# Another program order on GpSimd, TensorE and ScalarE, and immediate biases, in a windowed top-k attention block

### What does this kernel compute?

```python
h = layernorm(x) * (1 + ca) + sa                        # x: (2, 2048, 128)
q = relu(h @ enc_q); v = relu(h @ enc_v)                # per head, 8 heads of 16
m = softplus(base + 0.1 * mlp(mean(q) + ...))           # metric, per batch and head
# for every token: the 64 tokens before it (itself among them)
dist = sqrt(((k_window - q)**2 * m).sum(-1) + 1e-8)
topd, loc = top_k(-dist, 32)                            # the nearest 32 of the 64
infl = exp(-topd); infl /= infl.sum() + 1e-8
context = einsum(infl, v[top_idx])
gate = norm(q) > 0.2
context += gate * 0.1 * (q / norm(q)) @ (U[h] @ V[h])
x = x + ga * ((q * context) @ decoder)
h = layernorm(x) * (1 + cb) + sb
x = x + gb * (real(ifft(fft(h) @ w)) + bias)
```

### Which lines change?

GpSimd's, ScalarE's and TensorE's bodies do the same operations in another order, GpSimd's first expansion of tile 1 moves from ahead of the loop into it, and the constant biases of activations are written as immediates, so that the tile `eps` and the wait for it fall away. VectorE's body stays. The diff, without the declarations of `eps` and its semaphore:

```diff
@@ -432,19 +430,19 @@
 
             def body(i, e):
                 weigh(2 * i - 1, 1 - e, 1)
+                expand(i + 1, 1 - e, 0)
                 distance(2 * i, 0)
                 expand(i + 1, 1 - e, 1)
                 if isinstance(i, int) and i == 0:
                     for w in range(AHEAD, B * UNITS):
                         squares(w)
+                if e == 1:
+                    hebbian(i - 1)
+                weigh(2 * i, e, 0)
+                distance(2 * i + 1, 1)
                 refined(i - 1)
-                weigh(2 * i, e, 0)
                 scaled(i - 1)
-                distance(2 * i + 1, 1)
                 gated(i - 1, 1 - e)
-                if e == 0:
-                    hebbian(i)
-                expand(i + 2, e, 0)
 
             for w in range(AHEAD):
                 squares(w)
@@ -452,7 +450,6 @@
             pool.wait_ge(cleared, 3)
             expand(0, 0, 0)
             expand(0, 0, 1)
-            expand(1, 1, 0)
             run(pool, body)
 
         @block.scalar
...
@@ -481,7 +478,7 @@
 
                 tiles = slice(w * UT, (w + 1) * UT)
                 act.wait_ge(stats1_ready, w + 1)
-                then(a.activation(lnv1[:, tiles], mv1[:, tiles, 1], ACT.Ln, bias=eps[:, 0:1]))
+                then(a.activation(lnv1[:, tiles], mv1[:, tiles, 1], ACT.Ln, bias=1e-5))
                 a.activation(rstd1[:, tiles], lnv1[:, tiles], ACT.Exp, scale=-0.5).then_inc(rstd1_ready, 1)
 
             def modulated(w):
@@ -516,7 +513,6 @@
                 a.activation(met[:, 3, b:b + 1], met[:, 2, b:b + 1], ACT.Ln, bias=1.0).then_inc(softplus_ready, 1)
 
 
-            act.wait_ge(eps_ready, 1)
             rstd_unit(0)
             rstd_unit(1)
             act.wait_ge(mod_ready, 1)
@@ -541,7 +537,7 @@
 
                 if known(n, 2 * PAIRS):
                     need(act, dist2_ready, n + 1)
-                    a.activation(Y[:, u], Y[:, u], ACT.Ln, bias=eps[:, 1:2]).then_inc(chain, 1)
+                    a.activation(Y[:, u], Y[:, u], ACT.Ln, bias=1e-8).then_inc(chain, 1)
 
             def distance(n, u):
@@ -579,19 +575,19 @@
                 if known(k, PAIRS):
                     need(act, context_ready, k + 1)
                     need(act, newton_step, 5 * k - 1)
-                    a.activation(LD[:], pD, ACT.Ln, bias=eps[:, 1:2]).then_inc(lnden_ready, 1)
+                    a.activation(LD[:], pD, ACT.Ln, bias=1e-8).then_inc(lnden_ready, 1)
                     a.activation(CN[:], pC, ACT.Copy).then_inc(cn_ready, 1)
                     need(act, lnden_ready, k + 1)
                     a.activation(RD[:], LD[:], ACT.Exp, scale=-1.0).then_inc(rden_ready, 1)
-                    a.activation(DEN[:], pD, ACT.Identity, bias=eps[:, 1:2]).then_inc(den_ready, 1)
+                    a.activation(DEN[:], pD, ACT.Identity, bias=1e-8).then_inc(den_ready, 1)
 
             def query_norm(k):
 
                 if known(k, PAIRS):
                     need(act, norms_ready, k // 2 + 1)
                     need(act, heb_ready, k // 2)
-                    a.activation(LQ[:], pN, ACT.Ln, bias=eps[:, 2:3]).then_inc(lnq_ready, 1)
-                    a.activation(above[:], pN, ACT.Sign, bias=eps[:, 3:4]).then_inc(above_ready, 1)
+                    a.activation(LQ[:], pN, ACT.Ln, bias=1e-18).then_inc(lnq_ready, 1)
+                    a.activation(above[:], pN, ACT.Sign, bias=-0.04).then_inc(above_ready, 1)
                     a.activation(QH[:], pH, ACT.Copy, scale=0.1).then_inc(qh_copied, 1)
 
             def query_gate(k):
@@ -616,7 +612,7 @@
             def ln_spread(k):
                 if known(k, PAIRS):
                     need(act, spread2_ready, k + 1)
-                    a.activation(lnv2[:], spread2[:], ACT.Ln, bias=eps[:, 0:1], scale=1.0 / D).then_inc(lnv2_ready, 1)
+                    a.activation(lnv2[:], spread2[:], ACT.Ln, bias=1e-5, scale=1.0 / D).then_inc(lnv2_ready, 1)
 
             def rstd(k):
                 if known(k, PAIRS):
@@ -656,33 +652,33 @@
 
             def body(i, e):
                 scores(2 * i + 1, 1)
+                residual(i - 2)
                 centre(i - 2)
                 spread(i - 2)
+                ln_spread(i - 2)
                 weights_t(i - 1, 1)
-                ln_spread(i - 2)
+                rstd(i - 2)
                 ln_distance(2 * i, 0)
-                rstd(i - 2)
+                shift(i - 2)
                 distance(2 * i, 0)
-                shift(i - 2)
+                normed(i - 2)
                 influence(2 * i, 0)
-                normed(i - 2)
                 denominator(i - 1)
+                modulate(i - 2)
                 if isinstance(i, int) and i == 0:
                     hidden(1)
                     softplus(1)
                 scores(2 * i + 2, 0)
+                result(i - 2)
                 if e == 0:
                     query_norm(i)
                     values(i)
-                modulate(i - 2)
                 weights_t(i, 0)
+                ln_distance(2 * i + 1, 1)
                 if e == 0:
                     query_gate(i)
-                ln_distance(2 * i + 1, 1)
-                result(i - 2)
                 distance(2 * i + 1, 1)
                 influence(2 * i + 1, 1)
-                residual(i - 1)
 
             act.wait_ge(cleared, 2)
             run(act, body)
@@ -698,9 +694,6 @@
                 ins.then_inc(dve_step, 1)
                 dve.wait_ge(dve_step, steps[0])
 
-            for c, e in enumerate((1e-5, 1e-8, 1e-18, -0.04)):
-                last = v.memset(eps[:, c:c + 1], e)
-            last.then_inc(eps_ready, 1)
 
             def moments1(w):
@@ -1053,23 +1046,23 @@
                              stop=True).then_inc(y_ready, 1)
 
             def body(i, e):
+                weights_t(2 * i - 1, 1 - e, 1)
+                context(i - 1)
+                normed_t(i - 2)
                 scores(i + 1, 1 - e, 0)
                 if isinstance(i, int) and i == 0:
                     hidden(1)
                     metric(1)
                     pe.wait_ge(q_ready, B * UNITS)
                     pe.wait_ge(setup_done, 1)
-                weights_t(2 * i - 1, 1 - e, 1)
-                context(i - 1)
-                normed_t(i - 2)
+                feed_forward(i - 2)
                 if e == 0:
                     norms(i)
                     values(i)
-                scores(i + 1, 1 - e, 1)
-                feed_forward(i - 2)
                 if isinstance(i, int) and i == 0:
                     pe.wait_ge(softplus_ready, 2)
                 weights_t(2 * i, e, 0)
+                scores(i + 1, 1 - e, 1)
                 attention(i - 1)
 
             scores(0, 0, 1)
```

More of the change, by code:

```diff
@@ L119, in build @@
         bb = sb("bb", [P, 2])
-        eps = sb("eps", [P, 4])
         HM2 = sb("HM2", [P, B, NH])
@@ L184, in build @@
         dve_step = sem("dve_step")
-        eps_ready = sem("eps_ready")
         silu_exp_ready = sem("silu_exp_ready")
```

### What does the profiler show before the change?

How to read it: one execution, slowest core, us unless ns; L and a number is a source line. 1 busy time by engine, 2 the same in 40 slices (tenths; PEclk the granted TensorE clock), 3 DMA queues, 4 the chain that set the end, 5 groups by cost and what they waited for, 6 DMA issues and landing times.

```text
span 484.2 us, 19276 instructions
## 1 busy us (share of the span) xinstructions
PE 344.9 (71%) x6074; PEld 235.3 (49%) x6074; DVE 372.7 (77%) x3213; ACT 295.9 (61%) x969; POOL 269.8 (56%) x437
## 2 busy tenths in 40 slices
PE   3948677688767686766877776867686777768664
PEld 2524445465545454444654444545555544445553
DVE  5979978786988769797858879687969688796920
ACT  2656357665765566676657565666757575656853
POOL 2336465645645667566455567675656555676532
PEclk9967668975987779799778698797969786987955
DMA  8110101010010202010100202020101002020000
GB/s 269 31 69 3 68 4 48 35 41 33 19 60 5 73 5 73 5 46 33 41 33 5 73 5 73 5 73 5 50 23 46 33 5 73 5 73 7 7 7 12
DMA packets 20947, 19.07 MB, mean 39 GB/s; under 512 B 1984, under 2 KB 20544, under 8 KB 20928
## 3 DMA queue, kind: packets, MB, share of 16 engines
q1 hardware_dynamic: 20352, 17.31, 10.6%
q10 hardware_dynamic: 576, 1.52, 0.9%
HBM read 3.62 MB, written 2.10 MB: 12 GB/s over the span
## 4 chain that ended last, share of the span: by engine, by line
PE 39%; issue 27%; POOL 18%; ACT 9%; DVE 3%; DMA 2%; POOLq 2%; SPq 0%; ACTq 0%
POOL A L371 6%; PE bank L951 6%; PE bank L957 6%; PE bank L996 5%; PE bank L988 3%; POOL W L391 3%; PE bank L1027 3%; PE bank L952 2%; PE bank L1009 2%; PE bank L1050 2%; POOL Y L379 2%; DMA X<-x 2%; PE bank L1028 2%; PE bank L1017 2%; PE bank L972 2%
## 5 line engine op out<-in xcount | busy, mean ns | idle before, releaser
L838 DVE MATCH_REPLACE8 R<-top,R 128x67 f32<-128x67 f32 x768 | 154.7, 214 | 0.0
L574 ACT ACTIVATE WT<-bank 128x512 f32<-128x512 f32 x64 | 38.2, 597 | 137.3 <-PE bank L996 137.3
L835 DVE MAX8 top<-R 128x8 f32<-128x67 f32 x768 | 117.2, 216 | 0.0
L835 DVE MAX8 first<-S 128x8 f32<-128x67 f32 x256 | 39.7, 218 | 83.0 <-POOL W L391 75.3
L397 POOL TENSOR_TENSOR ND<-DEN,RD 128x128 f32<-128x128 f32 x32 | 14.6, 458 | 140.8 <-ACT DEN L586 140.8
L951 PE MATMUL bank<-KN,CO 128*32 128x268 f32 x512 | 54.5, 506 | 28.7 <-POOL A L371 20.1
L371 POOL TENSOR_TENSOR A<-Q,HM 128x512 f32 (+1 forms) x64 | 68.6, 1073 | 10.6 <-PE bank L957 6.9
L838 DVE MATCH_VALUE_LOAD R<-top,R 128x8 f32 x768 | 61.3, 80 | 0.0
L957 PE MATMUL bank<-KQ,A 128*32 128x67 f32 x2048 | 55.4, 266 | 0.0
L996 PE MATMUL bank<-CO,W 128*128 128x128 f32 x256 | 50.3, 330 | 6.1 <-POOL W L391 6.1
L1035 PE MATMUL bank<-X,CO 128*128 (+1 forms) x64 | 16.3, 339 | 49.8 <-ACT OUT L649 49.8
(11 more groups left out here) (127 smaller groups left out, 749.2 us busy)
## 6 DMA issues: line engine op xcount, KB each, us to landing
KQ<-Q SPq DMA_DIRECT2D x32, 160.0 KB, 2.1
KN<-QM SPq DMA_DIRECT2D x32, 160.0 KB, 2.1
HV<-HT SPq DMA_DIRECT2D x16, 160.0 KB, 2.1
X<-x SPq DMA_DIRECT2D x8, 256.0 KB, 7.7
out<-OUT SPq DMA_DIRECT2D x32, 64.0 KB, 1.5
CO<-consts ACTq DMA_DIRECT2D x1, 537.5 KB, 6.8
WE<-weights ACTq DMA_DIRECT2D x1, 449.0 KB, 4.4
WE<-weights ACTq DMA_DIRECT2D x1, 433.5 KB, 7.6
```

Of the source, the lines that this page charges most:

```text
L574: a.activation(WT[:, :, u].rearrange("p k g h t -> p k (g h t)"), pW[u], ACT.Copy, scale=1.0 / TAKEN).then_inc(wt_copied, 1)
L835: v.max(found[:, k], src[:, u, k]).then_inc(top8_found, 1)
L838: v.match_replace(R[:, u, k], found[:, k], src[:, u, k], TAKEN).then_inc(marked, 1)
```

### What were the times without the change?

| | |
|---|---|
| time, median of 3 | 488.34 us (486.49 to 497.57) |
| profiled execution, its own time | 486.06 us |
| span of its profile | 484.2 us |
| granted TensorE clock, mean | 0.804 |
| busy: PE (matmul) / PEld (weight load) | 344.9 us (71%) / 235.3 us (49%) |
| busy: DVE (VectorE) | 372.7 us (77%) |
| busy: ACT (ScalarE) | 295.9 us (61%) |
| busy: POOL (GpSimd) | 269.8 us (56%) |
| chain that ended last | PE 39%; issue 27%; POOL 18%; ACT 9%; DVE 3% |

### What happened to the run time?

The kernel now needs 12.5% less time.

| | before | after |
|---|---|---|
| time, median | 487.41 us (486.35 to 497.57, 4 runs) | 426.44 us (425.85 to 426.45, 4 runs) |
| ratio after / before | | 0.875, 95% interval 0.873 to 0.878 |
| span of the profile | 484.2 us | 424.6 us |
| mean granted TensorE clock | 0.804 | 0.851 |

The changed kernel takes 12.5% less time. Some executions of the kernel before were granted less clock and took about 2% longer (here the 497.57 us); all ratios leave these out. The spans differ by 59.6 us, 1.9 us for each of 31 tiles.

What follows compares the result with a forecast made beforehand. The prediction took TensorE's 9.7 us of work plus about 2 us of waits as the limit, 11.7 us a tile against 13.1; over 31 tiles some 46 us less, 442 us. It predicted 440 us, between 418 and 468.

Steps and rivals of the forecast that it cites:

- The step that was to free VectorE: GpSimd in the tile loop: `refined` moves behind `weigh(2i)` and `distance(2i+1)`, taking the 59.0 us wait off VectorE's path.
- the engine that was to bound the changed kernel: TensorE in the tile loop: 9.7 us of work and about 2 us of waits, 11.7 us a tile.
- VectorE waits for W, and it is the floor.: Tile loop: without the waits a tile takes VectorE's 10.25 us plus some 0.5 us, 10.8 us; 417 us in all.
- A denser TensorE might be granted less clock.: TensorE in the loop: at clock 0.65 a tile takes 13.8 us, 510 us in all; slower was given 0.05.
- Immediate biases are worth nothing.: ScalarE's activations: immediate biases put at zero gain, since they change no operation's size and ScalarE has idle time.

### Why the prediction named the gain but not its cause

**The main cause of the measured outcome** is that TensorE's and ScalarE's new orders fit each other: the transposes of W no longer queue behind the scores of the next tile, and the feed-forward stands ahead of the query products on both engines, so neither holds up the other. With those two orders alone the kernel took 442.7 us (ratio 0.909, 0.904 to 0.913). With the scores moved behind the transposes alone it took 475.8 us (ratio 0.976): the way from W(2i-1), the weights of a tile's second group, to the division by DEN got 1.45 us shorter, but 1.05 us came back further on, where TensorE waited for the feed-forward's H. With the feed-forward moved ahead of the query products on both engines as well, it took 445.1 us (0.913). That second move was not run without the first. The rest, down to 426.4 us, is brought by either of two smaller parts nearly alone: immediates added to the two orders give 430.8 us, GpSimd's order added to them gives 426.4 us. They don't add up, because VectorE is the limit from there on.

That the forecast of 440 us came so near is in part luck. The step that was to free VectorE was worth 3.0%, and the engine that was to bound the changed kernel did not. The time of a tile was taken as 13.1 us before and 11.7 us after, where it was 13.4 and 11.4 us: a gain of 46 us was forecast, and 61 us came.

- *VectorE waits for W, and it is the floor.* Right. The term was too low. The prediction took 10.25 us of work a tile and 0.5 us between groups, 10.8 us, and 417 us in all if every wait went. VectorE's work is 10.6 us (317.37 us in 29.8 tiles) and the gaps are 0.4 us a group, so the floor is 11.4 us, and the kernel stands on it. Two errors made the term low by 0.6 us: tiles were counted as 13 in 170 us, where VectorE's 1201 instructions are 12.5 tiles, and the gap was put in once a tile, where there are two.
- *The wait of 59.0 us for DEN goes off VectorE's path because `refined` moves behind `weigh(2i)`.* This is the step that failed. With that move alone the kernel took 470.3 us, 3.0% faster; GpSimd's wait for DEN (51.9 us in 150) became a wait for Y (34.0 us in 150). With GpSimd's old order put back in the changed kernel it took 430.8 us: GpSimd waited 31.4 us in 150 for DEN, and VectorE in the same stretch not once for W. The wait named in the profile was the last link of a ring (W of a tile's second group, its transposes, WT, DEN, `refined`, W of the next tile's first group). Its long part lay upstream: ScalarE idle 55.6 us in 170 for the transposes, after the change 1.5 us in 156. The prediction gave the new orders of TensorE and ScalarE no gain of their own, only less work queued ahead of TensorE's waits.
- *TensorE adds about 2 us of waits to 9.7 us of work, 11.7 us a tile, and holds the gain at 46 us.* TensorE did not bound the changed kernel: the chain that ended last is 80% VectorE and 7% TensorE, and VectorE has no wait in the loop but 0.4 us between its groups. The 2 us match the measured waits for WT, W and XN (9.6, 15.5 and 1.9 us over 13.7 tiles, 2.0 us a tile), but part of that match is luck, since the wait for W contains GpSimd's own wait for VectorE. The work was mis-sized: 9.0 us a tile (123.01 us over 13.7 tiles) at a granted clock of 0.89, where before it was 10.1 us (125.74 us over 12.5 tiles) at 0.82. So the median came out 14 us under the 440 predicted.
- *A denser TensorE might be granted less clock.* The opposite happened: the mean rose from 0.80 to 0.85. In one turn of the kernel before, TensorE was busy 0.71 us of 3.2 at 0.94 and was then granted 0.50 over the next 5.3 us, its lower level of 1.2 GHz, just where the transposes and the context stand (start and end us, length, busy us of PE, PEld, DVE, ACT and POOL, granted clock, DMA share, GB/s):

```profile
295.00:298.20 3.20, 0.71 (x4) 0.52 (x4) 3.20 (x31) 3.02 (x12) 2.58 (x4) 0.94 0.09 26
298.20:303.50 5.30, 4.59 (x74) 2.87 (x78) 4.67 (x43) 1.98 (x8) 2.23 (x3) 0.50 0.17 62
```

  The Trainium skill, "TensorE: Matmul & The Clock Gate", section "What's actually happening", says that the default state is throttled and activity releases it. The trace agrees in this stretch and in the means of the two kernels (0.80 before, 0.85 after). The changed kernel still drops: from 264 to 266 us, where its context runs, it was granted 0.50. How much of the gain is the higher clock was not separated, but it is not what decides: the scores moved alone had a mean clock of 0.86 and took 475.8 us, and with the feed-forward moved as well it was 0.83 and 445.1 us.
- *Immediate biases are worth nothing.* Right for the whole change: 426.4 us with them and 426.4 us without. Wrong as a statement on the operation. Each pointer costs 91 ns (507 to 416 ns), and where VectorE was not yet the limit, immediates alone took the kernel from 485.7 to 474.0 us, 2.4% (interval 1.9 to 2.9%); the shorter activations on the way from the transposes to DEN account for 0.18 us a tile of some 0.4, and the rest is open. The Trainium skill, "ScalarE: Activation LUTs", section "What ACT_TABLE_LOAD costs", gives about 93 ns for a pointer operand, and the trace agrees.

### What carries over to other kernels?

When a profile shows one engine waiting for another, follow the wait upstream until it reaches an engine that is busy with something the waiter doesn't need; moving only the last link lets the wait come back one link further (51.9 us for DEN in 150 us became 34.0 us for Y). Measure the whole ring and not one part of it: a move that made one part 1.45 us shorter made another 1.05 us longer. Judge the orders of two engines as a pair: here TensorE's scores alone were worth 2.4% and ScalarE's order alone cost 3.5%, and the two whole orders together gave 9.1%. Count iterations by the instructions of the busiest engine, not by waits, before dividing busy time into a floor.

### What did the runs show of the hardware?

- A bias given as a pointer to a 128x1 tile makes an activation 91 ns longer: 507 to 416 ns at 128x268, and alike at 128x1 (285 to 194 ns, the Ln of the layer norm's spread). Both are means from 220 to 370 us, of the kernel before and of the one with immediates alone.
- The four transposes of W took 1.12 us at a granted clock of 0.50 (at 300.66 us) and 0.60 us at 1.00 (at 308.37 us) in the kernel before. The three fastest kernels, which pack the same 6074 matmuls closest, had a mean clock of 0.85 to 0.88, the kernel before 0.80, and the slowest (ScalarE's order alone) 0.79. It is no strict ranking: with TensorE's scores alone moved the clock was 0.86 at 475.8 us.
- ScalarE did not take ready work out of its written order: it stood 3.32 us at the copy to WT while Y, ready at 299.4 us, waited behind it until 302.49 us. GpSimd did the same at `refined` in the kernel before: W(2i) stood behind it until 307.04 us, with both its inputs there by 304.3 us. The Trainium skill, "PSUM — Partial Sum Buffer", section "Engine vs sequencer instructions", calls the queues of ScalarE, VectorE and GpSimd strict FIFO, and these timelines agree for ScalarE and GpSimd.
